# Other places for the value products, projections, maxima and context turns among the attention scores

### Which function is being tuned?

```python
def _L0_attn_ref(embeddings, w_qkv):                       # (8, 512, 128), (128, 384)
    result = (embeddings @ w_qkv).reshape(b, s, 3, 16, 8)
    q, k, v = (jnp.transpose(result[:, :, n], (0, 2, 1, 3)) for n in range(3))
    scores = jnp.einsum('bnqd,bnkd->bnqk', q, k) / jnp.sqrt(jnp.float32(h))
    probs = jax.nn.softmax(scores, axis=-1)
    ctx = jnp.einsum('bnqk,bnkd->bnqd', probs, v)
    return jnp.transpose(ctx, (0, 2, 1, 3)).reshape(b, s, h)

x = _layernorm(x + _L0_attn_ref(x, w_qkv))
x = _layernorm(x + _L0_ffn_ref(x, ...))
```

### Which lines change?

Every constant that says behind which place of the 64 a product stands is set anew, and two conditions of ScalarE's copy of the contexts are written in terms of them. Number, shape and order of the value products stay; `bank_uses` deals the banks in the new order.

```diff
-WEIGH_AFTER = [11, 14, 20, 23, 26, 29, 32, 35, 41, 44, 47, 50, 56, 59, 62, SCORES + 2]
-MAX_AFTER = [5, 20, 38, 53]
+WEIGH_AFTER = [12, 15, 20, 23, 26, 29, 32, 35, 40, 43, 46, 51, 57, 60, 62, SCORES + 3]
+MAX_AFTER = [6, 20, 33, 54]
 
 LAST_MAX_AFTER = 32
-QK_AFTER = [5, 8]
-V_AFTER = 17
-CONTEXT_AFTER = [38, 53]
+QK_AFTER = [5, 9]
+V_AFTER = 18
+CONTEXT_AFTER = [38, 54]
 X1_AFTER, GATE_AFTER, COMBINE_AFTER = 41, 47, 56
...
-                            if i == 2 and not first:
+                            if i == WEIGH_AFTER[-1] - SCORES and not first:
                                 copy_context(2 * b - 1, 1, False)
-                            if i == 35:
+                            if i == WEIGH_AFTER[7]:
                                 copy_context(2 * b, 0, first)
```

### What did one profiled run look like?

How to read it: one execution, slowest core, us unless ns; L and a number is a source line. 1 busy time by engine, 2 the same in 40 slices (tenths; PEclk the granted TensorE clock), 3 DMA queues, 4 the chain that set the end, 5 groups by cost and what they waited for, 6 DMA issues and landing times.

```text
span 690.9 us, 13789 instructions
## 1 busy us (share of the span) xinstructions
PE 670.3 (97%) x3632; PEld 373.6 (54%) x3632; DVE 577.2 (84%) x1109; ACT 450.8 (65%) x860; POOL 359.9 (52%) x405
## 2 busy tenths in 40 slices
PE   7899999999999999999999999999999999999995
PEld 3333343443433443334335777777777777777773
DVE  7979999999999999999954777978788797978564
ACT  2277888888889898888897545445454545445431
POOL 3042533526335253344335867766766867766673
PEclk8579999999999999999999999999999999999998
DMA  5344242423324142251305041140606032150601
GB/s 166 105 155 139 93 157 67 142 69 102 114 84 133 61 137 79 84 161 32 113 3 225 21 197 50 56 205 0 260 0 259 1 144 116 37 222 0 261 0 31
DMA packets 33368, 73.98 MB, mean 107 GB/s; under 512 B 3616, under 2 KB 13088, under 8 KB 29120
## 3 DMA queue, kind: packets, MB, share of 16 engines
q1 hardware_dynamic: 32528, 71.46, 29.5%
q0 software_dynamic: 816, 2.23, 1.1%
HBM read 57.69 MB, written 15.47 MB: 106 GB/s over the span
## 4 chain that ended last, share of the span: by engine, by line
PE 84%; DVE 9%; issue 2%; POOL 2%; ACT 2%; DVEq 0%; POOLq 0%; ACTq 0%
PE ps_sum L1021 16%; PE ps_bank L1001 11%; PE ps_bank L1420 10%; PE ps_k L1454 9%; DVE maxima L921 8%; PE ps_k L1420 7%; PE ps_bank L1417 5%; PE ps_k L1008 5%; PE ps_k L1417 4%; PE ps_turned L1001 4%; PE ps_k L1450 2%; PE ps_k L1447 2%; PE ps_k L1448 2%; PE ps_turned L1049 1%; PE ps_bank L1049 1%
## 5 line engine op out<-in xcount | busy, mean ns | idle before, releaser
L875 ACT ACTIVATE probs<-ps_k 128x512 f32<-128x512 f32 x500 | 265.6, 604 | 46.1 <-PE ps_k L1008 43.3
L921 DVE TENSOR_REDUCE maxima<-ps_bank 128x1 f32<-128x512 f32 x384 | 245.5, 682 | 19.5 <-PE ps_bank L1001 13.1
L1262 POOL TENSOR_TENSOR hidden<-gated,weights 128x512 f32<-128x512 f32 x128 | 188.3, 1488 | 92.7 <-DVE gated L1371 82.3
L1008 PE MATMUL ps_k<-q_aug,k_aug 32*128 32x512 f32 x500 | 161.7, 491 | 0.6
L1001 PE MATMUL ps_bank<-k_aug,q_aug 32*128 32x512 f32 x384 | 138.2, 499 | 6.2 <-DVE maxima L921 4.7
L1021 PE MATMUL ps_sum<-probs,v_ones 128*32 128x512 f32 x1024 | 138.2, 612 | 0.3 <-ACT probs L875 0.3
L1001 PEld LDWEIGHTS ps_bank<-k_aug,q_aug 32*128 32x128 f32 x384 | 57.3, 191 | 108.9 <-DVE maxima L921 84.2
L732 POOL TENSOR_TENSOR shift<-shift_raw,ones 16x128 fp32r<-16x128 f32 x31 | 13.9, 447 | 186.4 <-ACT shift_raw L840 186.4
L1307 ACT ACTIVATE silu<-ps_k 128x512 f32<-128x512 f32 x64 | 38.3, 598 | 80.8 <-PE ps_k L1420 80.6
L921 DVE TENSOR_REDUCE maxima<-ps_turned 128x1 f32<-128x512 f32 x128 | 86.9, 679 | 2.2 <-PE ps_bank L1001 1.9
L1371 DVE TENSOR_TENSOR gated<-silu,ps_bank 128x512 f32<-128x512 f32 x80 | 53.6, 683 | 30.2 <-PE ps_bank L1420 16.5
(11 more groups left out here) (150 smaller groups left out, 939.9 us busy)
## 6 DMA issues: line engine op xcount, KB each, us to landing
weights<-combine_rows SPq DMA_DIRECT2D x32, 1024.0 KB, 7.8
k_aug<-k_rows SPq DMA_DIRECT2D x31, 256.0 KB, 2.6
q_aug<-q_rows SPq DMA_DIRECT2D x31, 256.0 KB, 3.0
q_rows<-qk_high SPq DMA_DIRECT2D x16, 256.0 KB, 2.9
k_rows<-qk_high SPq DMA_DIRECT2D x16, 256.0 KB, 3.1
net_raw<-w_nets POOLq DMA_DIRECT2D x17, 128.0 KB, 2.4
xT_sb<-xT SPq DMA_DIRECT2D x8, 256.0 KB, 2.9
q_rows<-qk_low SPq DMA_DIRECT2D x8, 256.0 KB, 3.0
```

The costliest lines, as they stand in the source:

```text
L875: act.activation(probs[:, t, h, :], score_slot(i, last)[:], ACT.Exp, scale=ATT_SCALE).then_inc(exp_done, 1)
L921: dve.tensor_reduce(maxima[:, parity, TILES * h + t:TILES * h + t + 1], bank("q", (i - UNIT * AHEAD) % SCORES)[:], AX_X, ALU.max).then_inc ...
L1008: return pe.matmul(score_slot(i, last)[:], k_aug[rows, g, t * P:(t + 1) * P], q_aug[rows, g, :], start=True, stop=True).then_inc(scores_k, 1)
L1262: pool.tensor_tensor(hidden[:, s % RING, :], gated[:, s % UP_RING, :], r.weights[:, e, :], ALU.mult).then_inc(hidden_done, 1)
```

### How fast was the old version?

| | |
|---|---|
| time, median of three runs | 691.87 us |
| span of the profiled execution | 690.9 us |
| TensorE busy | 670.3 us, 97% |
| VectorE busy | 577.2 us, 84% |
| ScalarE busy | 450.8 us, 65% |
| GpSimd busy | 359.9 us, 52% |
| 184 to 236 us: TensorE, VectorE, ScalarE busy, of 52 us | 51.48, 49.40, 45.63 us |
| granted TensorE clock, 184 to 236 us | 1.00 of full speed |

### Did it help?

The kernel needs nearly the same time, 0.41% less.

The changed kernel takes 689.31 us against 691.74 us in the same comparison, eight executions of each: a ratio of 0.9959 (0.9945 to 0.9974), or 2.4 us gained where 8 were forecast.

A forecast was written before the change was run, and what follows sets the result against it. VectorE, taking score maxima, was held to bound a middle batch; 1.4 us of pauses removed less 0.2 to 0.3 left about 1.1 us a batch, 8 us over seven: 691.9 - 8 = 684 us, between 679 and 690.

The forecast's parts named there:

- shorten a batch by 1.1 us: Middle batch of the loop: pauses removed give 1.4 us, uneven gaps cost back 0.2 to 0.3, leaving about 1.1 us.
- the 0.54 us behind place 56: VectorE pause at 199.50: place 56's score waited for place 54's exponential; context turn now between them, 0.5 us off.
- the 0.23 behind place 50: VectorE pause at 194.99: place 50 finds its ring one bank short; block comes one place later, 0.2 us goes.
- the 0.50 behind place 20: VectorE pause at 218.03: stays, as block and turn still share place 20.
- The 0.61 around the projections: VectorE pause at 210.13, after first query-key projection and turned maxima, which stood together: parted, they give back perhaps 0.4 us.
- over seven batches' worth of maxima 8 us: Whole kernel: about 1.1 us a batch over seven batches' worth of maxima gives 8 us, 691.9 to 684 us.
- The rival named in the prediction: Two-score gaps and place 33's turn each empty VectorE's queue by half a microsecond: about 696 us; slower given 0.10.

### Why was the prediction wrong?

**The loop: near in size, one pause misread.** The prediction reckoned that the new places among the 64 of a batch (at each, TensorE makes two score tiles) would remove pauses of VectorE and shorten a batch by 1.1 us; it fell from 42.12 to 41.15 us, by 0.97. Three of the four pauses it named did what was forecast: the 0.54 us behind place 56 and the 0.23 behind place 50 went, and the 0.50 behind place 20 stayed at 0.51. The 0.61 around the projections was misread: it was put behind the first projection, but in the trace of before it ends with the score behind the second one (the score starts at 209.59 us, the maximum at 210.13). Of it 0.4 was to come back, but 0.20 and 0.32 were left, so that parting the turned maxima from the first projection gave back 0.1. All pauses shown in a batch add up to 2.03 us before and 1.18 after. No run moved one constant of the loop alone, so which of them removed which pause is read from the time lines and not shown by a run.

Over seven batches 0.97 us are 6.8 us. With the new places in the loop and the old ones in the second half of the last batch the kernel took 686.07 us against 692.43, which is 6.4 us less. The traces agree: from ScalarE's first copy of a turned context to the start of the last maximum it is 349.73 - 70.30 = 279.4 us before and 342.59 - 69.68 = 272.9 after, 6.5 less, at a granted clock of 1.00 throughout in both (first and second row; ScalarE's time line of either kernel):

```profile
70.30 0.38 ACT L351 COPY context_raw<-ps_turned 128x288 f32<-128x288 f32 x1
```

```profile
69.68 0.38 ACT L351 COPY context_raw<-ps_bank 128x288 f32<-128x288 f32 x1
```

**The step that failed: "over seven batches' worth of maxima 8 us" had no term for the second half of the last batch.** That half batch has other work and another bottleneck: no maxima, five score slots in place of three, the gate and routing among the scores, and ScalarE as the engine that sets the pace. The constants were moved there as well, and there they lose. This is the main cause of the small outcome: the same kernel gains 0.91% with the old places in that half and 0.41% with the new ones, about 3.5 us of 692. In the traces the last maximum came 7.1 us earlier (342.59 against 349.73 us) and the first work on the experts only 1.5 (369.86 against 371.32). That 689.31 us still lies between the 679 and 690 us of the prediction is owed to the width of that range and not to its sum.

**How they lose, first by waits.** In the changed kernel the value product behind place 46 stands ahead of the gate and waits for the exponentials it weighs, and then only one score stands between it and the gate's 1 us (TensorE's time line):

```profile
351.42 1.06 PE L1021 MATMUL ps_sum<-probs,v_ones 128*32 128x512 f32 x8 [0.55 <-ACT probs L875]
352.42 0.50 PE L1008 MATMUL ps_turned<-q_aug,k_aug 32*128 32x512 f32 x1
352.84 1.06 PE L454 MATMUL ps_bank<-gate_w,x1T 128*128 128x16 f32 x8
353.84 0.80 PE L1008 MATMUL ps_k<-q_aug,k_aug 32*128 32x512 f32 x3
353.85 0.79 PE L1008 MATMUL ps_bank<-q_aug,k_aug 32*128 32x512 f32 x1
354.57 1.94 PE L1021 MATMUL ps_sum<-probs,v_ones 128*32 128x512 f32 x8
```

With the old places three scores come first, the gate follows, and then the product, whose exponentials are by then done (TensorE's time line of the kernel with the old places in that half):

```profile
351.75 0.49 PE L1010 MATMUL ps_k<-q_aug,k_aug 32*128 32x512 f32 x1
351.76 0.50 PE L1010 MATMUL ps_bank<-q_aug,k_aug 32*128 32x512 f32 x1
351.76 0.50 PE L1010 MATMUL ps_turned<-q_aug,k_aug 32*128 32x512 f32 x1
352.19 1.06 PE L456 MATMUL ps_bank<-gate_w,x1T 128*128 128x16 f32 x8
353.18 1.06 PE L1023 MATMUL ps_sum<-probs,v_ones 128*32 128x512 f32 x8
```

From the start of the last maximum to the gate it is 352.84 - 342.59 = 10.3 us with the new places and 352.19 - 343.77 = 8.4 with the old. ScalarE hardly idles for it so far: between 345 and 354 us of the changed kernel its time line shows one pause, of 0.40 us.

**Then by the clock.** Right behind that stretch a value product of eight matmuls takes 1.94 us in place of 1.06, the clock being at its lower level for about 10 us. ScalarE then waits for scores, longest here (its time line in the changed kernel):

```profile
362.29 0.60 ACT L875 ACTIVATE probs<-ps_turned 128x512 f32<-128x512 f32 x1 [1.21 <-PE ps_turned L1008]
364.58 1.08 ACT L875 ACTIVATE probs<-ps_k 128x512 f32<-128x512 f32 x2 [1.70 <-PE ps_k L1008]
```

From 354 us to the experts the pauses shown on ScalarE add up to 5.1 us, and with the old places in that half to 0.4; that is most of the 5.7 us by which the half batch is longer in this execution.

How much is the clock's and how much the waits' can only be estimated. The changed kernel's eight executions took 687.45 and 688.04 us at a mean clock of 0.976 and 0.974, 689.2 to 689.9 at 0.971 and 0.972, and 691.1 and 691.2 at 0.967. Its best lies 1.4 us above the 686.07 of the kernel with the old places in that half, and its median another 1.9; by this estimate the first is the waits and the second the clock. Another kernel, with the new places 40, 43 and 46 but the old later ones in that half, speaks for less in waits: its three executions at 0.975 to 0.977 took 686.3 to 686.7 us, 0.2 to 0.7 above 686.07. The mean clock of an execution without a profile does not say where it fell, so the split stays open. That the fall hangs on what TensorE does there is shown: with two products of about 1 us that nobody reads, put behind places 44 and 46, the profiled execution was granted 1.00 throughout that half, though at 688.94 us they cost what they saved.

**The rival named in the prediction** (the short gaps, and the turn of maxima behind place 33, empty VectorE's queue) did not come about: behind the value product of place 35, two places after that turn, a pause of 0.15 us is all that is seen.

### What carries over to other kernels?

A schedule that is tuned for the steady batch should be tried apart in the first and the last one: there the bottleneck can be another engine, and a constant shared by both can give back in half a batch much of what seven earned: here about 3.5 us of 6.4. When a sum is "gain of a batch times the batches", add a term for each stage that shares the constants and read its own waits. Where an in-order engine has a product that waits and a product that releases another engine's work, try the one that releases first: with the three value products around the gate back at their old places, and nothing else, the kernel took 0.9922 of the time before in place of 0.9959 (686.40 and 689.31 us, in two comparisons); which of the three counts was not tried.

### What did the runs show of the hardware?

TensorE's clock fell to half without any long gap. The longest wait shown on TensorE between 345 and 354 us of the changed kernel is 0.55 us, and waits of 0.40, 0.31 and 0.50 us in the kernel before, at 354.71, 370.06 and 371.62 us, left its clock at 1.00. The ends of matmuls in a trace are modelled, so waits may be hidden in the busy time of either. The Trainium skill, "TensorE: Matmul & The Clock Gate", section "A second HAM failure mode: psum-queue depth-cycling", tells of a bf16 kernel that cycles through PSUM banks and idles briefly between groups of matmuls so often that its clock swings between the two levels. The trace agrees in that the clock fell, to 0.50 at 355 to 360 us, with no long wait before it; that many short idles brought it about is not shown here.

I had not expected that so small a shift in the order would matter to the clock. Moving three value products by one place each, and nothing else, changed one of six executions with a mean clock of 0.972 or less into six of eight, and within the changed kernel the time went from 687.45 us at 0.976 to 691.17 at 0.967. The kernel before has a fall of its own, in the first batch (view by stages of its profile, then of the changed kernel's):

```profile
60.00:70.00 10.00, 9.90 (x69) 3.44 (x65) 8.37 (x15) 7.33 (x15) 3.06 (x6) 0.83 0.41 121
```

```profile
60.00:70.00 10.00, 9.76 (x75) 3.82 (x67) 9.75 (x17) 8.22 (x19) 0.62 (x2) 1.00 0.39 119
```

Its executions part as well: of twelve in one comparison six at 0.971 took 692.3 to 693.4 us and five at 0.976 to 0.978 took 691.1 to 691.8.

Nor did I expect the price of half a clock to be seen on ScalarE, whose exponentials took 0.60 us at either clock while it waited 1.21 and 1.70 us for scores.
